# Two constant bf16 products ahead of each pair's wait in three gather passes of a graph network

### What does this kernel compute?

```python
out = jax.ops.segment_sum(h_src * w[..., None], dst, num_segments=n)      # L0: typed graph attention
agg = jax.ops.segment_sum(xw[src] * norm[:, None], dst, num_segments=n)   # L1: graph convolution
agg = jax.ops.segment_sum(alpha[:, None] * xw[src], dst, num_segments=n)  # L1: graph attention
```

### What does the change do?

A helper issues two matmuls of constants. Both write all 512 columns of the pair's PSUM bank, which the pair's own first product then overwrites. It stands behind the wait for the bank and ahead of the wait for the rows, which is moved down. `c.slide` is a bf16 constant of 128 partitions by 160 x 8 columns; `CH` is 16, so the weights are 128 x 128 and the moving operand is 128 x 512.

```diff
+def spin(pe, c, bank):
+
+    for _ in range(2):
+        pe.matmul(bank, c.slide[:, 0:CH, :].rearrange("p n h -> p (n h)"),
+                  c.slide[:, CH:CH + 4 * CH, :].rearrange("p n h -> p (n h)"), start=True, stop=True)
@@ aggregate; attend is changed in the same way, with its own indices
                 if u == 0:
                     pe.wait_ge(hot, j + 1)
-                pe.wait_ge(weighted, n + 1)
                 if n >= deep:
                     pe.wait_ge(summed, n - deep + 1)
+                spin(pe, c, part[:, n % deep, :])
+                pe.wait_ge(weighted, n + 1)
                 for k in range(K2):
                     last = pe.matmul(part[:, n % deep, 0:wide], one[:, j % 2, k, u, :], msg[:, n % 4, k, :], start=(k == 0), stop=(k == K2 - 1))
@@ convolve_and_mix
                     pe.wait_ge(hot, n // U + 1)
-                pe.wait_ge(ready, at[u] + 1)
                 if n >= 3:
                     pe.wait_ge(summed, n - 2)
+                spin(pe, c, part[:, n % 3, :])
+                pe.wait_ge(ready, at[u] + 1)
```

### Where does the old version spend its time?

How to read it: one execution, slowest core, us unless ns; L and a number is a source line. 1 busy time by engine, 2 the same in 40 slices (tenths; PEclk the granted TensorE clock), 3 DMA queues, 4 the chain that set the end, 5 groups by cost and what they waited for, 6 DMA issues and landing times. The chain is left out here.

```text
span 3881.6 us, 46500 instructions
## 1 busy us (share of the span) xinstructions
PE 2600.9 (67%) x12282; PEld 1942.2 (50%) x12282; DVE 1473.3 (38%) x3263; ACT 1063.8 (27%) x2760; POOL 1354.8 (35%) x1347
## 2 busy tenths in 40 slices
PE   2599446666567599999815776674464666666497
PEld 2465224444346478888713444453353555554275
DVE  4655134545464010000042111214774443445755
ACT  1022223333332112322211343332202333333211
POOL 1022356656610400000043656664005566563100
PEclk7699767767777799999956888777656888787698
DMA  4045423333300105655423223332083222221001
GB/s 155 23 160 187 128 81 88 92 81 90 96 22 24 68 17 180 196 183 186 152 66 96 86 84 87 91 91 67 34 266 88 80 84 85 79 83 53 23 0 33
DMA packets 237630, 367.36 MB, mean 95 GB/s; under 512 B 64933, under 2 KB 167666, under 8 KB 237429
## 3 DMA queue, kind: packets, MB, share of 16 engines
q0 software_dynamic: 63632, 179.42, 16.2%
q1 hardware_dynamic: 144286, 154.53, 12.7%
q10 hardware_dynamic: 29510, 31.06, 2.3%
HBM read 303.28 MB, written 61.61 MB: 94 GB/s over the span
## 5 line engine op out<-in xcount | busy, mean ns | idle before, releaser
L1056 POOL DMA_INDIRECT ag_rows<-rows,e_bsrc x392 | 389.7, 994 | 459.1 <-POOLq L75 231.0
L1271 POOL DMA_INDIRECT at_rows<-values,e_brow x392 | 396.1, 1011 | 283.6 <-SPq L1282 142.3
L2380 POOL DMA_INDIRECT cm_rows<-rows,e_bsrc x392 | 370.9, 946 | 286.7 <-issue 109.9
L1347 PE MATMUL at_part<-at_msg,x 128*128 128x265 f32 x880 | 314.3, 507 | 172.6 <-DVE at_msg L1502 105.0
L1081 PE MATMUL ag_part<-ag_msg,ag_one 128*128 128x258 f32 x880 | 266.6, 447 | 214.0 <-ACT ag_one L1096 90.1
L2449 PE MATMUL cm_part<-cm_rows,cm_one 128*128 x880 | 271.7, 460 | 188.6 <-SPq L2387 67.5
L1347 PEld LDWEIGHTS at_part<-at_msg,x 128*128 128x128 f32 x880 | 201.9, 247 | 260.0 <-DVE at_msg L1502 113.3
L1081 PEld LDWEIGHTS ag_part<-ag_msg,ag_one 128*128 128x128 f32 x880 | 191.4, 225 | 271.5 <-ACT ag_one L1096 97.2
L2449 PEld LDWEIGHTS cm_part<-cm_rows,cm_one 128*128 128x128 f32 x880 | 189.9, 228 | 265.8 <-issue 238.9
L2524 DVE TENSOR_TENSOR h<-h,cm_part 128x256 f32 x220 | 92.5, 421 | 500.8 <-DMA y_y<-expert_out,slots 225.3
L1937 POOL DMA_INDIRECT y_y<-expert_out,slots x50 | 47.4, 948 | 626.3 <-PEq L72 611.4
(11 more groups left out here) (553 smaller groups left out, 4497.7 us busy)
## 6 DMA issues: line engine op xcount, KB each, us to landing
x_w<-in_L_ffn_W1p SPq DMA_DIRECT2D x32, 1024.0 KB
x_w<-in_L_ffn_W2p SPq DMA_DIRECT2D x32, 1024.0 KB
values<-p_hv ACTq DMA_DIRECT2D x25, 1088.0 KB, 4.9
p_brow<-local_row SPq DMA_DIRECT2D x44, 320.0 KB, 3.7
q_brow<-local_row SPq DMA_DIRECT2D x44, 320.0 KB, 4.8
q_lrow<-low_row SPq DMA_DIRECT2D x49, 256.0 KB, 4.1
expert_in<-z_z POOLq DMA_DIRECT2D x8, 1024.0 KB
x_xr<-expert_in SPq DMA_DIRECT2D x32, 256.0 KB, 2.8
```

The source lines that it names most:

```text
L1056: pool.indirect_dma_start(rows[:, b % slots, k, :], None, table, bass.IndirectOffsetOnAxis(index[:, k, b:b + 1], 0)).then_inc(gathered[b % ...
L1271: pool.indirect_dma_start(rows[:, b % RING, k, :], None, table, bass.IndirectOffsetOnAxis(e.block_row[:, k, b:b + 1], 0)).then_inc(gathere ...
L1347: last = pe.matmul(part[:, n % deep, 0:wide], one[:, n // U % 2, k, n % U, :], msg[:, n % 4, k, :], start=(k == 0), stop=(k == K2 - 1))
L2380: pool.indirect_dma_start(rows[:, b % SLOTS, k, :], None, table, bass.IndirectOffsetOnAxis(e.block_src[:, k, b:b + 1], 0)).then_inc(gather ...
```

### How fast was the old version?

| | |
|---|---|
| median of 3 runs | 3872.34 us (3872.05 to 3883.8) |
| the profiled execution | 3883.39 us, span 3881.6 us |
| mean granted TensorE clock | 0.795 |
| TensorE busy | 2600.9 us (67%) |
| VectorE, ScalarE, GpSimd busy | 1473.3, 1063.8, 1354.8 us |
| `attend` | first pair at 525.0 us, last at 1151.2 us |
| `convolve_and_mix` | 2083.6 to 2682.9 us |
| `aggregate` | 2956.6 to 3576.9 us |

### What was expected?

No single limit: gathers, one-hots, weighted rows and matmuls form a ring. Products cost 87 us a pass, the clock returns 46, some 120 us in all; a third reaches the end: 3872 + 40 = 3912 us, between 3825 and 3985.

### Faster or slower?

The kernel now needs 0.92% more time.

The changed kernel takes 3915.76 us (median of 10 runs), the kernel before, run beside it, 3882.37 us: a ratio of 1.0092, with a 95% interval of 1.0071 to 1.0113. It is slower by 0.9%. The ratio is that of the means of the runs, which are 36 us apart; the two medians are 33 us apart.

What follows compares the result with a forecast made beforehand.

Steps and rivals of the forecast that it cites:

- The price of a product: Two added 512-column bf16 products per pair take TensorE 0.85 us at the lower clock, 0.43 us at full, 0.53 us at the mean.
- The clock's return: In the three passes TensorE's granted clock rises from 0.82 to 0.93, worth 46 us a pass.
- TensorE's added time: 87 us of exposed products a pass, less the clock's 46 us: TensorE some 40 us a pass later, 120 us in all.
- the hidden quarter: The one pair in four whose added products were taken as hidden in TensorE's waits; three in four were exposed.
- What the waits hide: Products are hidden only where TensorE waits right behind them, for weighted or gathered rows; three pairs in four are exposed.
- The share that reaches the end: A third of TensorE's 120 us delay over the passes reaches the kernel's end, 40 us.
- Nothing is hidden at the one-hots: TensorE's wait for one-hots, 82.3 us in 500 us of the last pass, stands ahead of the products and hides nothing.
- What GpSimd does: In 500 us of the last pass GpSimd waits 105.1 us for freed slots; gathers fill the other four fifths.
- The other side: A gain: clock stays full, returning 76 us a pass against 47 us of products, giving 3830 us; chance of faster 0.28.

### Why was the prediction right, and which of its terms were not?

The forecast was 3912 us from 3872, 40 us or 1.0% slower; the kernel came out 0.9% slower, 3916 us against 3882. The main cause of the loss is that the constant products hold TensorE for 0.44 us in every pair at the full clock, 340 us in the three passes, and that the higher clock they bring returns only about 164 us of it. TensorE is busy for 175 us longer (1216 to 1391 us), and a fifth of that reaches the end. With the waits in the new order but no products, the time was that of the kernel before (ratio 1.000, 0.998 to 1.002); with one, two and four products it was 0.4%, 0.9% and 2.6% longer. Two products of 8 columns, which left the clock at 0.80 and TensorE busy for 91 us longer, cost 0.7%: added time of TensorE costs without wide products and with nothing returned as well.

- **The price of a product.** It was estimated from a bf16 product of another line: 0.85 us a pair at the lower clock, 0.43 us at the full one, 0.53 us at a mean near 0.8. The trace has 0.83 us for a pair behind a long wait, 0.44 us at the full clock, and 340 us over 660 pairs, 0.52 us on average. Right.
- **The clock's return.** The forecast was a rise from 0.82 to 0.93, worth 46 us a pass. The passes started lower and rose less, from 0.73, 0.80 and 0.81 to 0.84, 0.88 and 0.88; yet the return was about 164 us, 55 us a pass: 121 us on the pair's own products and 43 us on the others. The size was right within a fifth, while the rise that it was worked out from was too large. A mean clock counts TensorE's idle time too, and does not tell how much of its work ran at the lower level.
- **TensorE's added time.** The forecast of 40 us a pass was for products not hidden by a wait; with the hidden quarter, which also counts as busy, its sum gives 117 less 46, or 71 us. Measured were 48, 59 and 68 us, 58 on average. Somewhat too high, as the return was larger.
- **What the waits hide.** One product in four was taken as hidden, which takes the forecast's own loss from 71 to 40 us. With the products behind the wait for rows the loss was 1.8%, 71 us, at the same clock; ahead of it 0.9%, 36 us. The waits for rows that went are 108 us of matmul idle time, about a third of the products' 340 us. Right in size, though it rested on no count: the window that was read showed 15 waits for weighted rows at some 175 pairs.
- **The share that reaches the end.** A third was a guess. With no wait for rows filled, 71 us of loss stand against 147 us or somewhat more of added TensorE time: two fifths to a half. This share too low and the added time too high nearly cancel, so that the total fits within 4 us is partly luck.
- **Nothing is hidden at the one-hots.** It was right that the wait for them stood ahead of the products. Putting the products ahead of it did not help: that kernel was 1.1% slower than the one before, no better than the change.
- **What GpSimd does.** The forecast took the time in which GpSimd does not wait for freed slots, four fifths, as filled by gathers. In the last pass it is busy for 372.0 of 620.7 us, 60%; part of the rest is idle time of its own (84.2 us in the window that was read). The sum did not use this.
- **The other side.** For a gain the clock had to stay at the full level. It did not do so even with four products a pair, where it was 0.90 to 0.93 and the kernel 2.6% slower.

The loss is not spread evenly. The attention passes, in which VectorE weights the rows between the gather and TensorE, grew by 18 and 26 us; the convolution, where TensorE takes gathered rows directly, by 4 us, which is within the scatter of a pass. It was longer by 36 us only with four products a pair. Why its slack is larger was not tested.

### What carries over to other kernels?

A product issued only to keep TensorE's clock up is paid for wherever the engine is not about to wait, and it fills only a wait that stands behind it: the same two products cost 0.9% ahead of the wait for rows and 1.8% behind it. That is no assurance of a gain: ahead of the wait for one-hots too they gained nothing. Before adding one, count the waits that it can fill, and set half of the time that the other products spend at the lower clock, all that can come back, against the product's time in every iteration. Here the clock returned some 164 us of TensorE time for 340 us of products. To measure such a return, count from the start of one instruction to the start of the next; a group's busy time changes with what is put between its instructions.

### What did the runs show of the hardware?

- Two bf16 products of 8 columns with their weight loads are not free: they lengthened the distance from pair to pair from 0.87 to 1.01 us at the full clock, and cost the kernel 0.7% (1.0045 to 1.0091). They left the granted clock at 0.797, while the same instructions with 512 columns raised it to 0.837. With the same number of instructions, the columns moved the clock.
- The granted clock rose with each product more, and by less at four: on average over the runs it was 0.80 with none, 0.817 with one, 0.837 with two and 0.862 with four, which is 0.020 for each of the first two and 0.012 for each of the last two.
- Long waits for one-hots remain in every version (the longest in each lasts 12.5 to 38.1 us), and the first products behind them run at the lower of the two clock levels (1.2 GHz). In the changed kernel each of the twelve waits from 4.4 to 37.8 us was followed by a constant product of over 600 ns, where 390 ns was usual behind the shorter ones. Behind a wait of 8.45 us two constant products took 1.03 us, and 0.59 us when TensorE had been at work:

```profile
3304.83 1.03 PE L661 MATMUL ag_part<-slide 128*128 128x512 bf16 x2 [8.45 <-ACT ag_one L1104]
3305.66 1.93 PE L1089 MATMUL ag_part<-ag_msg,ag_one 128*128 128x258 f32 x4
...
3312.23 0.59 PE L661 MATMUL ag_part<-slide 128*128 128x512 bf16 x2
```
